# Two-block Householder steps: another order of the block updates and the dots between them

**Profiler page.** How to read it: one execution, slowest core, us unless ns; L and a number is a source line. 1 busy time by engine, 2 the same in 40 slices (tenths; PEclk the granted TensorE clock), 3 DMA queues, 4 the chain that set the end, 5 groups by cost and what they waited for, 6 DMA issues and landing times.

```text
span 1552.5 us, 25400 instructions
## 1 busy us (share of the span) xinstructions
PE 1246.1 (80%) x5862; PEld 1006.8 (65%) x5862; DVE 1231.8 (79%) x6134; ACT 680.9 (44%) x2428; POOL 356.8 (23%) x1884
## 2 busy tenths in 40 slices
PE   5888888999986667777455665466999999999998
PEld 4666677777764555555334343264778789999997
DVE  7999999988888888888899999996772355555555
ACT  2333333344443444322132543341334587968676
POOL 5233333333345555555300000002000011010100
PEclk9999999999999999999988787787999999999999
DMA  6000000000000000000000000000000000000001
GB/s 177 1 1 1 1 1 1 1 1 1 2 1 1 1 1 1 1 1 1 1 1 0 1 1 0 1 1 1 1 1 1 1 1 1 1 1 28 1 29 55
DMA packets 23404, 12.65 MB, mean 8 GB/s; under 512 B 5075, under 2 KB 22230, under 8 KB 23254
## 3 DMA queue, kind: packets, MB, share of 16 engines
q1 hardware_dynamic: 23254, 11.03, 2.6%
HBM read 6.83 MB, written 4.19 MB: 7 GB/s over the span
## 4 chain that ended last, share of the span: by engine, by line
DVE 56%; PE 32%; issue 9%; ACT 2%; DVEq 1%; DMA 0%; POOL 0%; POOLq 0%
PE bank L888 8%; DVE A L1127 5%; PE bank L890 5%; PE bank L897 4%; DVE RC L1210 4%; DVE O L1218 4%; DVE junk L1060 3%; DVE zc L1121 3%; DVE pa L1206 3%; DVE wk L1111 3%; DVE O L1214 3%; DVE pc L1084 3%; PE pair L888 3%; DVE gqn L1098 2%; DVE A L1117 2%
## 5 line engine op out<-in xcount | busy, mean ns | idle before, releaser
L494 ACT ACTIVATE ncp<-pc,RC 128x2 f32<-128x2 f32 (+1 forms) x254 | 75.0, 295 | 305.6 <-DVE RC L1087 305.6
L715 PE MATMUL bank<-O,y 128*128 128x2 f32 x510 | 142.4, 349 | 65.2 <-DVE y L1060 59.6
L700 PE MATMUL bank<-ident,O 128*128 128x128 f32 x382 | 148.2, 457 | 51.4 <-DVE O L1104 38.2
L645 ACT ACTIVATE H<-bank,gate_b 128x128 f32<-128x128 f32 (+2 forms) x468 | 166.9, 466 | 50.9 <-PE bank L890 37.9
L715 PEld LDWEIGHTS bank<-O,y 128*128 128x128 f32 x510 | 127.8, 311 | 77.6 <-issue 72.0
L700 PEld LDWEIGHTS bank<-ident,O 128*128 128x128 f32 x382 | 60.1, 198 | 139.6 <-DVE O L1104 139.6
L723 PE MATMUL pair<-ident,pc 128*128 128x128 f32 x381 | 145.4, 451 | 4.5 <-DVE pc L1084 1.1
L888 PE MATMUL bank<-O,WlT 128*128 128x128 f32 (+1 forms) x672 | 144.9, 327 | 4.6 <-DVE O L1486 2.8
L323 POOL TENSOR_TENSOR ym<-y,below 128x2 f32<-128x2 f32 (+1 forms) x254 | 49.1, 193 | 351.2 <-DVE y L1070 250.3
L1117 DVE SCALAR_TENSOR_TENSOR A<-pair,cx,A 128x254 f32<-128x254 f32 (+63 forms) x380 | 121.6, 320 | 0.4 <-issue 0.2
L888 PEld LDWEIGHTS bank<-O,WlT 128*128 128x128 f32 x672 | 110.8, 191 | 16.4 <-ACT H L645 8.3
(11 more groups left out here) (458 smaller groups left out, 3465.9 us busy)
## 6 DMA issues: line engine op xcount, KB each, us to landing
X<-in_x SPq DMA_DIRECT2D x2, 2048.0 KB, 11.4
out<-X SPq DMA_DIRECT2D x32, 128.0 KB, 1.9
adj_sb<-in_adj SPq DMA_DIRECT2D x1, 256.0 KB, 2.9
W1s<-in_L_gnn_W SPq DMA_DIRECT2D x1, 64.0 KB, 8.9
W2s<-in_L_gnn_W SPq DMA_DIRECT2D x1, 64.0 KB, 3.1
Wg0s<-in_L_gnn_Wg SPq DMA_DIRECT2D x1, 64.0 KB, 2.8
Wg1s<-in_L_gnn_Wg SPq DMA_DIRECT2D x1, 64.0 KB, 2.8
Wl<-in_L_gnn_Wih SPq DMA_DIRECT2D x1, 0.5 KB, 6.5
```

The costliest lines, as they stand in the source:

```text
L494: a(ncp[:, bs], pc[:, bs], ACT.Identity, scale=RC[:, k, 1:2]).then_inc(S["ncp_ready"], 1)
L645: ins = a(gates[:, q, i, 0:n], gate_at(p, q, i), fn, bias=gate_b[:, p - 1, i:i + 1])
L700: ins = nc.tensor.transpose(xb[:, b * P:(b + 1) * P], R[:, b, k, 0:1].to_broadcast([P, P]), idf)
L715: ins = mm(sb_[:, 0:2], y[:, 1:2].to_broadcast([P, P]), R[:, 1, k, :], start=True, stop=(k >= P - 1))
```

**Timings so far.**

| what | before |
|---|---|
| time, median of 3 runs | 1554.34 us |
| span of the profiled execution | 1552.5 us |
| TensorE busy | 1246.1 us (80%) |
| VectorE busy | 1231.8 us (79%) |
| ScalarE busy | 680.9 us (44%) |
| chain that ended last: VectorE | 56% |
| chain that ended last: TensorE | 32% |
| chain that ended last: issue | 9% |
| line 1070 (y0), 60 to 580 us: idle of VectorE before it, 116 times | 7.2 us |

**Reference program.**

```python
deg = jnp.sum(A, axis=0) + jnp.sum(A, axis=1) - jnp.diagonal(A)
d_inv_sqrt = jnp.where(deg > 0, jax.lax.rsqrt(deg), 0.0)
L = jnp.diag(deg) - A
L_norm = d_inv_sqrt[:, None] * L * d_inv_sqrt[None, :]
_, U = jnp.linalg.eigh(L_norm)
...
h = jax.nn.relu(agg @ W1 + b1)
out = h @ W2 + b2
return jnp.einsum('nm,bmd->bnd', U, out)
```

**Patch.** The lower block gets both of its updates first. The upper block's row update follows, then the lower block's dot of the next step, and only then the upper block's second update, `half`, and the upper block's dot. A step with one block keeps its order.

```diff
+            def update_by_p(k, b):
+                c, e = k + 2, P if b == 0 else N
+                stt(out=A[:, b, c:e], in0=prow[:, c:e], scalar=cx[:, b:b + 1], in1=A[:, b, c:e], op0=ALU.mult, op1=ALU.add).then_inc(S["add1" if b else "add0"], 1)
+
+            def update_by_z(k, b):
+                c, e = k + 2, P if b == 0 else N
+                if c < e:
+                    dve.wait_ge(S["z_ready"], k + 1)
+                    dve.wait_ge(S["add1" if b else "add0"], k + 1)
+                    stt(out=A[:, b, c:e], in0=bank[4 - k % 2][:, c:e], scalar=zc[:, b:b + 1], in1=A[:, b, c:e], op0=ALU.mult, op1=ALU.add).then_inc(S["upd1" if b else "upd0"], 1)
+
             for k in range(K):
...
                 dve.wait_ge(S["xrow_ready"], k + 1)
-                ts(half[:, 0:1], x0, 0.0, 0.5, ALU.is_lt, ALU.subtract).then_inc(S["half_ready"], 1)
+                if b0:
+                    ts(half[:, 0:1], x0, 0.0, 0.5, ALU.is_lt, ALU.subtract).then_inc(S["half_ready"], 1)
                 for b in reversed(bl):
                     e = P if b == 0 else N
+                    if b == 0:
+                        if k:
+                            update_by_z(k - 1, 0)
+                        ts(half[:, 0:1], x0, 0.0, 0.5, ALU.is_lt, ALU.subtract).then_inc(S["half_ready"], 1)
                     if k:
                         dve.wait_ge(S["upd1" if b else "upd0"], k)
...
-                for b in reversed(range(2)):
-                    e = P if b == 0 else N
-                    if b in todo:
-                        stt(out=A[:, b, c0 + 1:e], in0=prow[:, c0 + 1:e], scalar=cx[:, b:b + 1], in1=A[:, b, c0 + 1:e], op0=ALU.mult, op1=ALU.add).then_inc(S["add1" if b else "add0"], 1)
-                    if b == 1:
-                        dve.wait_ge(S["ncp_ready"], k + 1)
-                        dve.wait_ge(S["w_ready"], k + 1)
-                        stt(out=zc[:, bs], in0=cx[:, bs], scalar=wk[:], in1=ncp[:, bs], op0=ALU.mult, op1=ALU.subtract, reverse1=True).then_inc(S["z_ready"], 1)
-                dve.wait_ge(S["z_ready"], k + 1)
-                for b in todo:
-                    e = P if b == 0 else N
-                    if b == 0:
-                        dve.wait_ge(S["add0"], k + 1)
-                    stt(out=A[:, b, c0 + 1:e], in0=xb[:, c0 + 1:e], scalar=zc[:, b:b + 1], in1=A[:, b, c0 + 1:e], op0=ALU.mult, op1=ALU.add).then_inc(S["upd1" if b else "upd0"], 1)
+                update_by_p(k, 1)
+                dve.wait_ge(S["ncp_ready"], k + 1)
+                dve.wait_ge(S["w_ready"], k + 1)
+                stt(out=zc[:, bs], in0=cx[:, bs], scalar=wk[:], in1=ncp[:, bs], op0=ALU.mult, op1=ALU.subtract, reverse1=True).then_inc(S["z_ready"], 1)
+                update_by_z(k, 1)
+                if 0 in todo:
+                    update_by_p(k, 0)
```

**Outcome.** New time over old: 1.0132, so slower.

The changed kernel takes 1574.67 us, the median of 4 runs (1574.46 to 1574.84), against 1554.18 us before on the same chip. The ratio is 1.0132, 95% interval 1.0118 to 1.0147: slower by 20.5 us.

What follows compares the result with a forecast made beforehand. VectorE was taken to set each wide step's length. 8.3 us over 52 steps plus 3.8 us over 48, less 0.4 us over 27, gave 11.7 us: 1554.3 to 1566.0 us. Forecast 1565 us, range 1558 to 1570 us.

Steps and rivals of the forecast that it cites:

- zc: Wide steps: the lower block's second update, straight behind zc, starts 0.25 us after it, not 0.12; about 0.12 us lost per step.
- The return from y01: Wide steps: a shorter VectorE wait for TensorE's product y01 before y0 cuts the loss, to 0.06 us near step 81.
- the prediction's two steps: Early step, y0 0.12 us behind its predecessor; near step 81, 0.22 us; a line between puts y01 binding from about step 52.
- The dots: Wide steps: the upper block's dot, with only `half` between it and its update, waits an estimated 0.04 us more.
- The way to a faster kernel: Wide steps: zc forwarded early, wait nearly nil, y01 saving 0.05 us per step that waited; about 1551 us, chance of faster 0.05.

**Why the prediction was wrong.**

The direction and the place were right: slower, and all of it in the 127 steps with two live blocks (20.1 us of the 20.5 us in the trace up to the last of them). The size was not: 11.7 us were added up (the time forecast lay 1 us below that sum, without a reason), and 20.5 us came.

**Main cause of the outcome.** The new order puts readers close behind their writers on VectorE: the lower block's second update straight behind zc, and each dot with only one operation between it and the update that it reads. With the wait for zc taken away, and the wait for the row update ahead of it written first, the kernel took 1559.1 us, 15.6 us less than the changed kernel's 1574.7 us; with the waits of the two dots taken away it took 1562.2 us, 12.5 us less. Together that is 28.1 us (the two were not taken away at once). The change itself showed 20.5 us, and the difference of 7.6 us is, if the two add up, what the vanished wait for TensorE's y01 gave back. The traces, summed over all wide steps, give much the same: the operation behind zc starts 15.2 us later in all, the lower dot 4.9 us and the upper dot 6.6 us later than what stood in their places before, and y0 comes 9.5 us sooner behind the operation ahead of it; the remaining 3 us or so are spread over the other intervals.

**zc, right.** The prediction had the operation behind zc start 0.25 us after it instead of 0.12 us, a loss of 0.12 us a step, which over 127 steps is 15.2 us. The traces show 0.24 to 0.25 us, and 15.2 us in sum. Taking the wait for zc away by itself gave only 7.6 us, because the wait for the lower row update, written second, then held the operation; with that wait written first it was 15.6 us.

**The return from y01, right in size.** The prediction let the shorter wait for y01 take back what separates 127 steps at 0.16 us, 20.3 us, from its 11.7 us: 8.6 us. By the difference above it is 7.6 us, by the sum over the traces 9.5 us. That y01 begins to bind near step 52 does not follow from the prediction's two steps alone, of which the early one shows no wait, but the trace of before bears it out: y0 stands about 0.12 us behind the operation ahead of it up to step 51, and farther from step 52 on. The claim that y01 would again set the pace from about step 100, so that the loss would vanish there, did not hold, because VectorE lost more than was reckoned (next point): at step 100 the stretch from the lower row update to y0 takes 1.79 us against 1.70 us before. In the changed kernel y0 stands 0.11 to 0.12 us behind the operation ahead of it to the last wide step, where that stretch takes 1.66 us against 1.61 us before, at the same 129 columns: the loss is 0.05 us there, not nil.

**The dots, the step that failed.** The prediction estimated "0.04 us more of waiting" for the upper dot and had no term for the lower one: 5.1 us over 127 steps. With the waits of both dots taken away the kernel took 12.5 us less. The upper dot does start 0.04 to 0.05 us later behind `half`, so that term was nearly right. The missing part is mainly the lower dot, which has only the upper block's row update between it and the update that it reads. That row update lets its successor start after 0.18 us at 47 columns and after 0.14 us at 16, and the dot came after 0.22 to 0.23 us at every width, because it still waited for the lower second update. Of that, 5.2 us hang on the order of the dot's two waits alone: with the wait for the fresh update ahead of the wait for the row xb the kernel took 1569.5 us.

**The way to a faster kernel, refuted.** The prediction allowed for a gain if zc's result reached its reader with hardly a wait. In the changed kernel the reader starts 0.03 to 0.04 us after the end of zc's record, so nothing is forwarded ahead of that end.

**Covering zc is not enough.** In a kernel with zc covered as before and only the upper block's second update behind the lower dot, the time was 1570.3 us: the wait had moved to the upper dot, which started 0.30 us behind the start of the update that it reads, at 49 columns. And the number of waits is not the cause: the old order with as many instructions in all took 1560.6 us, 6.1 us more than before and not 20.5 us. There the second update waits for zc twice, which the change does not write, and starts 0.30 us behind zc in a narrow step, against 0.24 us in the changed kernel.

**What to carry to other kernels.**

On an engine that works through short dependent operations, cost an order by the distance from each result's start to its first reader, in start-to-start times, and check every pair that the new order brings together: an operation that is busy is not yet cover, it has to outlast its neighbour's end. Lost overlap does not show as idle time; the busy time grows by the loss while the instruction count stays. Where an operation waits for two things, write the wait for the result that comes last first, if the order is free; for the lower dot alone that was worth 5.2 us here.

**What the runs showed of the hardware.**

Back to back, a VectorE operation on 2 columns gives way to the next after 0.12 to 0.13 us although its record lasts 0.21 us; if the next one waits for its result it starts after 0.24 to 0.25 us. The Trainium skill, in "VectorE: DVE Perf Modes", section "The DRAIN you can't avoid", says of a chain of copies that the semaphore between them costs nothing extra. Here the pair with the wait takes twice as long as the pair without it, so for these short operations the measurement decides against it.

```profile
L1075 DVEq EVENT_SEMAPHORE  x1: 21/21/21, 414.9 to 414.9; - x1
```

```profile
L1078 DVEq EVENT_SEMAPHORE  x1: 21/21/21, 407.4 to 407.4; - x1
```

In the changed kernel it carries the wait for the fresh update. It starts at 414.90 us, 0.04 us after that update's end, and the dot starts 0.11 us behind it, 0.14 us after the end. In the other order it carries the older wait, for the row xb, and is through by 407.42 us, while the update still runs to 407.55 us; the dot, which now waits for the update itself, starts 0.06 us after that end. That one edit was worth 5.2 us. In the old order with additional waits the second wait for zc went into such an instruction as well, and moved a start behind zc from 0.24 to 0.30 us. Why a start behind such an instruction takes this long, no run here shows.

The Trainium skill, in "Perfetto Trace Analysis", section "Identifying Dependency Chains", says that instructions that wait on multiple engines may have EventSemaphore instructions put ahead of them for the additional conditions. The traces agree, and show it here for two waits on VectorE's own results as well: the changed kernel has 506 such instructions more, 380 with the second updates and 126 with the lower dots, while VectorE's count of operations stays at 6134. The page counts 502 instructions more, as it lists 4 matmuls fewer.
